# Edge loops in turns of eight visits, with visit table and edge places in SBUF

### What is the reference?

```python
# 0: GCN
out = segment_sum(h[src] * norm[:, None], dst) + b
# 1: gated both ways (a[:, 0] is src, a[:, 1] is dst)
rij, rji = r[a[:, 0]] * e, r[a[:, 1]] * e
out = segment_sum(rij, a[:, 1]) + segment_sum(rji, a[:, 0])
# 2: attention
s = exp(clip(sum(K[src] * Q[dst] / sqrt(DH), -1), -5, 5))
wV, z = segment_sum(V[src] * s, dst), segment_sum(s, dst)
# 3: relational attention with time, type and hyperbolic distance
q_dst, k_src = Q[dst] + rel_q[type], K[src] + rel_k[type] + time_emb @ Wt + bt
logits = alpha * (q_dst . k_src) / sqrt(DH) * decay - (1 - alpha) * beta * |m[src] - m[dst]| * decay
agg = segment_sum((V[src] + rel_v[type]) * softmax_by_dst(logits), dst)
```

### What does the change do?

Turns are of eight visits (`TV = 8`), still with four buffers (`slot(b) = b % 4`); index tiles get eight. The visit table is kept in SBUF as two integer rows that the engines load registers from, eight at a time. The place of each edge in its visit's window is computed once at setup (`net.rel`, and as bf16 rows in DRAM, `rel_rows`). `hot` compares `iota` with it. `pt` is no longer a transposed `hot`: the visit's row of places is broadcast to 128 partitions by a DMA and compared with the partition's number. Building and window adds are shifted by a visit or more across turns.

```diff
-def look_up(net, eng, regs, i):
-    eng.load(regs, net.visits[bass.ds(i * (2 * R), 2 * R)].rearrange("(o a) -> o a", o=1))
+def look_up_units(net, eng, i):
+    regs = visit_registers(net, eng)[0]
+    eng.load(regs, net.unit_tab[0:1, bass.ds(i * TV, TV)])
+def look_up_bases(net, eng, i, lag=0):
+    eng.load(regs, net.base_tab[0:1, bass.ds(i * TV + (TV - lag), TV)])
-def visit_loads(net, eng, i, b, unit, dst, base, base_in, base_used):
-    eng.wait_ge(base_used[b], i)
-    eng.dma_start(dst[:, b, :], net.dst_cols[:, bass.ds(unit * K4, K4)]).then_inc(base_in[b], 16)
-    eng.dma_start(base[:, b:b + 1], bc(net.visit_base[bass.ds(i * R + b, 1)].rearrange("(o a) -> o a", o=1), [P, 1])).then_inc(base_in[b], 16)
+def load_sources(net, eng, i, b, unit, idx, idx_in, got):
+    eng.wait_ge(got[slot(b)], nth(i, 0) * 64)
+    eng.dma_start(idx[:, b, :], net.dram["src_tiles"][:, bass.ds(unit * K4, K4)]).then_inc(idx_in[b], 16)
+def load_places(net, eng, i, b, places, places_in, pt_in):
+    s = slot(b)
+    eng.wait_ge(pt_in[s], nth(i, b))
+    eng.dma_start(places[:, s, :], bc(net.rel_rows[bass.ds(i * TV + b, 1), :], [P, UNIT])).then_inc(places_in[s], 16)
+def build_turned(net, eng, i, b, places, places_in, pt, pt_in, q_in):
+    eng.tensor_scalar(pt[:, s, :], places[:, s, :], net.rank[:, 0:1], None, ALU.is_equal).then_inc(pt_in[s], 1)
-    return eng.scalar_tensor_tensor(out=hot[:, b], in0=bc(net.iota[:, :].unsqueeze(1), [P, K4, P]), scalar=base[:, b:b + 1],
-                                    in1=bc(dst[:, b, :].unsqueeze(2), [P, K4, P]), op0=ALU.add, op1=ALU.is_equal)
+    return eng.tensor_tensor(hot[:, slot(b)], bc(net.iota[:, :].unsqueeze(1), [P, K4, P]),
+                             bc(net.rel[:, bass.ds(i * TV + b, 1), :].rearrange("p v k -> p (v k)").unsqueeze(2), [P, K4, P]), ALU.is_equal)
-        mm = eng.transpose(turned[h][:, k, :], hot[:, b, k, :], ident)
-    eng.activation(pt[:, b], turned[b % len(turned)][:, :, :], ACT.Copy).then_inc(pt_in[b], 1)
...
 edges_gated, gpsimd (pull: gather a visit's rows; push: add them to the tables)
-                for i in turns(eng, n_turns):
-                    for b in range(R):
-                        gather_unit(eng, marks, i, b, xs, x1, idx, idx_in, got)
-                    for b in range(R):
...
+                for b in range(2):
+                    pull(0, b)
+                for i, final in rolling(eng, last_turn(net, eng)):
+                    for b in range(TV):
+                        for visit in later(i, b, 2, final):
+                            pull(*visit)
+                        push(i, b)
 edges_gated, vector (before to_i) and scalar (before total)
-                            eng.wait_ge(tab_added[k], i * (16 * R))
+                            eng.wait_ge(tab_added[k], (i * TV + max(b - 3, 0)) * 16)
...
 edges_gated, edges_attention, edges_relational, sync
-                    visit = look_up(net, eng, regs, i)
-                    for b in range(R):
-                        source_loads(net, eng, i, b, unit, idx, idx_in, got)
-                        visit_loads(net, eng, i, b, unit, dst, base, base_in, hot_in)
...
+                    units, bases = look_up_units(net, eng, i), look_up_bases(net, eng, i)
+                    for b in range(TV):
+                        load_sources(net, eng, i, b, units[b], idx, idx_in, got)
+                    for b in range(TV):
+                        load_places(net, eng, i, b, places, places_in, pt_in)
+...
 edges_weighted, vector
-                for b in range(3):
+                for b in range(2):
                     build(0, b)
                 for i, final in rolling(eng, last_turn(net, eng)):
-                    visit = look_up(net, eng, regs, i)
-                    for b in range(R):
-                        weigh(i, b, visit[b][0])
-                        for visit_later in later(i, b, 3, final):
-                            build(*visit_later)
+                    units = look_up_units(net, eng, i)
+                    for b in range(TV):
+                        weigh(i, b, units[b])
+                        for visit in later(i, b, 2, final):
+                            build(*visit)
```

More of the change, by code:

```diff
@@ L269, in setup, with rows_of, part_rows, slot @@
     net.parts = net.table("parts", (TB, EP), BF16)
[L270 to L273, removed]
+    net.rel_rows = net.table("rel_rows", (VMAX, UNIT), BF16)
+    net.ends = net.table("ends", (2, NU))
+    setup_edges(net)
+    setup_visits(net)
+    setup_degrees(net, x_row, tabs)
+def rows_of(table, lo, n=GC):
+    return table[bass.ds(lo, n), :].rearrange("(t p) d -> p t d", p=P)
+def part_rows(table, g, width):
+    return table[bass.ds(g * GC, GC), :].rearrange("(t p) (c d) -> p t c d", p=P, d=width)
+def slot(b):
+    return b % R
+def nth(i, b):
+    return i * (TV // R) + b // R
+def none_below(n):
+    return max(n, 0) if isinstance(n, int) else n
+def past(i, b, k):
+    return slot((b - k) % R), none_below(i * (TV // R) + (b - k) // R + 1)
+def after(i, b, k):
+    return not isinstance(i, int) or i * TV + b >= k
+def setup_edges(net):
+    nc, dram, ends = net.nc, net.dram, net.ends
     HU = NU // 2
@@ L394, in setup @@
         all3 = n.sb("all3", [P, 3, NU])
[L395 to L398, removed]
-        pb = n.ps("pb", [P, 3, GC])
-        loaded, dve, spread, chunk, chunk_ready, written, marks = (n.sem(s) for s in (
-            "loaded", "dve", "spread", "chunk", "chunk_ready", "written", "marks"))
-        PER = 12
+        v, ge, got = n.sb("v", [P, C]), n.sb("ge", [P, C, NU]), n.sb("got", [P, C, NU])
+        unit, first, base = n.sb("unit", [P, C]), n.sb("first", [P, C]), n.sb("base", [P, C])
+        base0, unit_i = n.sb("base0", [P, 1]), n.sb("unit_i", [P, C], I32)
+        count = n.sb("count", [1, 1], I32)
+        dst_i = n.sb("dst_i", [P, C, UNIT], I32)
+        dst_f = n.sb("dst_f", [P, C, UNIT])
+        rel_b = n.sb("rel_b", [P, C, UNIT], BF16)
+        pb = n.ps("pb", [P, 3, GC])
+        tabs = n.ps("tabs", [1, 2, VMAX])
+        turned = [n.ps(f"turned{c}", [P, K4, P], BF16) for c in range(C)]
+        loaded, dve, spread, table, tabs_in, turned_in, written = (n.sem(s) for s in (
+            "loaded", "dve", "spread", "table", "tabs_in", "turned_in", "written"))
+        got_rows = n.gather_sems("got_rows", 1)[0]
+        every = [P, C, NU]
         with nc.Block() as block:
@@ L409, in _ @@
                 eng.wait_ge(loaded, 48)
+                eng.wait_ge(table, 13 + 2 * C)
+                eng.dma_start(net.rel_rows.rearrange("(c p) e -> p c e", p=P), rel_b[:, :, :]).then_inc(written, 16)
+                eng.wait_ge(written, 16)
+            @block.gpsimd
+            def _(eng):
+                eng.iota(v[:, :], pattern=[[P, C]], base=0, channel_multiplier=1,
+                         allow_small_or_imprecise_dtypes=True).then_inc(dve, 1)
+                eng.wait_ge(table, 13)
+                for c in range(C):
+                    gather(eng, dst_i[:, c, :], dram["dst_turned"], unit_i[:, c:c + 1]).then_inc(got_rows, 16)
             @block.vector
@@ new lines, in _ @@
+                table_steps.done(eng.tensor_tensor(first[:, :], v[:, :], first[:, :], ALU.subtract))
+                table_steps.settle()
+                table_steps.done(eng.tensor_reduce(base[:, :], got[:, :, :], AX, ALU.add))
+                table_steps.settle()
+                table_steps.done(eng.tensor_scalar(base[:, :], base[:, :], base0[:, 0:1], None, ALU.add))
+                table_steps.settle()
+                table_steps.done(eng.scalar_tensor_tensor(out=base[:, :], in0=first[:, :], scalar=float(P), in1=base[:, :],
+                                                          op0=ALU.mult, op1=ALU.add))
@@ new lines, in _ @@
+                table_steps.settle()
+                table_steps.done(eng.tensor_scalar(base[:, :], base[:, :], float(NP - P), None, ALU.min))
+                table_steps.done(eng.tensor_scalar(unit[:, :], unit[:, :], float(NU - 1), None, ALU.min))
+                table_steps.settle()
+                table_steps.done(eng.tensor_copy(unit_i[:, :], unit[:, :]))
+                assert table_steps.n == 13, table_steps.n
+                eng.wait_ge(got_rows, 16 * C)
+                for c in range(C):
+                    table_steps.done(eng.tensor_copy(dst_f[:, c, :], dst_i[:, c, :]))
@@ new lines, in _ @@
+                table_steps.settle()
+                for c in range(C):
+                    table_steps.done(eng.tensor_scalar(rel_b[:, c, :], dst_f[:, c, :], base[:, c:c + 1], None, ALU.subtract))
+                eng.wait_ge(tabs_in, 1)
+                eng.tensor_copy(net.unit_tab[:, :], tabs[:, 0, :])
+                eng.memset(net.base_tab[:, 0:TV], 0)
+                eng.tensor_copy(net.base_tab[:, TV:TV + VMAX], tabs[:, 1, :])
+                for c in range(C):
+                    eng.wait_ge(turned_in, c + 1)
```

(113 more changed lines are left out.)

664 lines of the change are left out of this document (313 added, 351 removed).

### What does the profiler show before the change?

How to read it: one execution, slowest core, us unless ns; L and a number is a source line. 1 busy time by engine, 2 the same in 40 slices (tenths; PEclk the granted TensorE clock), 3 DMA queues, 4 the chain that set the end, 5 groups by cost and what they waited for, 6 DMA issues and landing times. The chain is left out here.

```text
span 8886.2 us, 124219 instructions
## 1 busy us (share of the span) xinstructions
PE 5082.3 (57%) x28457; PEld 3799.4 (43%) x28457; DVE 4338.5 (49%) x9585; ACT 1128.1 (13%) x2476; POOL 5152.5 (58%) x4828
## 2 busy tenths in 40 slices
PE   2588883333333333333366666555999995166656
PEld 1477772333333333333244454323555553055544
DVE  7311114443434333433555555566777776444447
ACT  0111111000000000000111111121111111011112
POOL 0377775788888888888567777404555552022221
PEclk9755555666666666666688888775555555588877
DMA  3122222444444444444444444316777775022210
GB/s 113 39 55 55 55 55 72 96 92 91 85 86 91 90 85 86 91 90 85 109 113 106 105 105 105 77 55 170 201 204 202 201 202 128 12 70 70 69 46 12
DMA packets 1211149, 860.56 MB, mean 97 GB/s; under 512 B 658283, under 2 KB 1025203, under 8 KB 1210155
## 3 DMA queue, kind: packets, MB, share of 16 engines
q0 software_dynamic: 266240, 436.47, 22.5%
q1 hardware_dynamic: 835027, 368.94, 16.8%
q10 hardware_dynamic: 109824, 54.54, 2.1%
HBM read 679.52 MB, written 179.83 MB: 97 GB/s over the span
## 5 line engine op out<-in xcount | busy, mean ns | idle before, releaser
L1088 POOL DMA_INDIRECT tab<-l_total,l_to_i x832 | 1356.9, 1631 | 253.6 <-issue 226.2
L1169 PE MATMUL l_pres<-l_xd,l_same 128*128 128x128 f32 x1664 | 359.5, 383 | 1354.8 <-DVE l_xs L1133 1354.8
L692 POOL DMA_INDIRECT l_ks<-kvm,l_idx x832 | 798.1, 959 | 573.0 <-issue 210.5
L692 POOL DMA_INDIRECT l_kvs<-kv,l_idx x832 | 884.1, 1063 | 384.8 <-issue 224.1
L692 POOL DMA_INDIRECT l_xs<-x,l_idx x832 | 848.6, 1020 | 258.6 <-issue 224.2
L692 POOL DMA_INDIRECT l_msg<-hs,l_idx x832 | 801.4, 963 | 272.5 <-issue 209.2
L1169 PEld LDWEIGHTS l_pres<-l_xd,l_same 128*128 128x128 f32 x1664 | 306.0, 275 | 1398.5 <-DVE l_xs L1133 1398.5
L743 DVE SCALAR_TENSOR_TENSOR l_hot<-iota,l_base,l_dst 128x512 f32<-128x512 f32 x624 | 455.6, 750 | 484.3 <-DMA l_base<-visit_base 254.6
L1871 PE MATMUL l_q<-l_slab,l_pt 128*128 128x256 bf16 x2496 | 682.4, 412 | 0.0
L780 ACT ACTIVATE l_pt<-l_turned 128x512 bf16<-128x512 f32 (+1 forms) x624 | 372.6, 597 | 2321.9 <-PE l_turned L771 1956.3
L771 PE MATMUL l_turned<-ident,l_hot 128*128 128x128 f32 x1664 | 361.4, 373 | 495.9 <-DVE l_hot L756 347.4
(11 more groups left out here) (355 smaller groups left out, 10258.3 us busy)
## 6 DMA issues: line engine op xcount, KB each, us to landing
l_ea<-in_ea SPq DMA_DIRECT2D x208, 256.0 KB, 2.8
l_src_all<-in_src_row SPq DMA_DIRECT2D x208, 256.0 KB, 3.6
v_rows<-l_ks ACTq DMA_DIRECT2D x208, 256.0 KB, 4.0
l_v<-v_rows SPq DMA_DIRECT2D x208, 256.0 KB, 2.7
l_slab<-q_parts SPq DMA_DIRECT2D x416, 96.0 KB, 2.3
l_slab<-x_parts SPq DMA_DIRECT2D x208, 96.0 KB
l_slab<-m_parts SPq DMA_DIRECT2D x208, 96.0 KB
l_base<-visit_base SPq DMA_DIRECT2D x1040, 0.5 KB, 2.7
```

What stands on the lines that cost most here:

```text
L692: return eng.indirect_dma_start(out=out, out_offset=None, in_=table, in_offset=bass.IndirectOffsetOnAxis(ap=idx, axis=0))
L1088: eng.indirect_dma_start(out=tabs[k], out_offset=bass.IndirectOffsetOnAxis(ap=to_i[:, b, k:k + 1], axis=0), in_=total[:, b, k, :], in_offs ...
L1169: mm = eng.matmul(pres[h][:, k, :], same[:, b, k, :], xd[:, b, k, :], start=True, stop=True)
```

### What were the times without the change?

| what | value |
|---|---|
| median of 3 (range) | 8870.83 us (8855.21 to 8886.1) |
| profiled execution, its own time | 8886.1 us |
| its span in the trace | 8886.2 us |
| busy: PE, PEld, DVE, ACT, POOL | 5082.3, 3799.4, 4338.5, 1128.1, 5152.5 us |
| instructions | 124219 |
| first loop's gathers, busy and idle before them (of it "issue") | 801.4 and 272.5 (209.2) us |
| 1555 to 4300 us (second loop): POOL and PE busy, granted clock | 2214.60 and 1026.02 of 2745 us, 0.64 |
| 4500 to 5700 us (third loop): POOL and PE busy, granted clock | 855.07 and 755.74 of 1200 us, 0.86 |
| 6000 to 7300 us (fourth loop): POOL and PE busy, granted clock, DMA share | 722.65 and 1188.06 of 1300 us, 0.50, 0.74 |

### Did it help?

Slower: a run takes 0.8% more time than it did.

The changed kernel takes 8949.33 us (8942.98 to 8954.54), the kernel before 8876.24 us in the same comparison: ratio 1.008, 95% interval 1.0065 to 1.0094. It is slower by 0.8%, 73 us.

A forecast was written before the change was run, and what follows sets the result against it. GpSimd's issue of indirect transfers was taken to pace the first three loops, with TensorE nearly full in the fourth and VectorE waiting in the fifth; savings of 40, 0, 110, 100 and 230 us, setup 0, gave minus 480: 8390 us (8220 to 8610).

The forecast's parts named there:

- Second loop: `edges_gated`, 2717.7 us: at most 61.8 us to win, about 2 us a turn lost to waiting for table additions; sum 0.
- Third loop: `edges_attention`, paced by GpSimd's transfers: most of its 160.7 us of other waiting goes, minus 110 us.
- Fourth loop: `edges_relational`, 1371 us: transposes and their wait cost 157 us; minus 100 taken, as loads stand behind eight index loads.
- First loop: `edges_gcn`, paced by GpSimd issuing transfers: little but issue, minus 40 us.
- Fifth loop: `edges_weighted`: VectorE waits 149.9 + 82.6 us in 104 visits for bases, buffers and the register load; minus 230 us.
- The forecast floor: In `edges_weighted`, TensorE needs about 2.6 us a visit, 550 us in all.
- The rival: Eight-visit loop bodies overflow the instruction store; 130 turns wait some 4 us each, 520 us, ending near 8910 us; slower: 0.04.

### Why was the prediction wrong?

The forecast was 8390 us (8220 to 8610) and the kernel took 8949.3 us. The main cause is the order of one DMA queue. In the changed kernel SyncE issues the index loads of all eight visits of a turn before any other load of the turn, and some of these wait for the last gather of the turn before. The places of the next turn's first visit, which VectorE needs three visits early, sit behind them. In the second loop GpSimd, which sets the pace there, then stands 13.46 us once a turn. With the index loads moved beside each visit's other loads in that loop alone, the kernel took 8617.4 us instead of 8949.3 (332 us less); in the second, third and fourth loops, 8342.8 us (607 us less, 0.940 of the time before). So the parts that were meant to save did save, and one reordering in the same change took more back.

Step by step:

- **Second loop, forecast 0, measured +379 us.** This is the step that failed. The prediction set at most 61.8 us to win against some 2 us a turn lost, since at a turn's start the table additions of the whole last turn must have landed. That wait is there, with 3.8 us a turn (the kernel took 100 us less with it made exact), so it was mis-sized by two. What was missed is the queue order, 332 us. The prediction saw this order, "the place and slab loads stand behind eight index loads", but charged it to the fourth loop alone, where GpSimd has other waiting in any case; the second has the same code, and GpSimd sets its pace. The prediction did not compare, for that loop, how far ahead the load is wanted (three visits) with how late it can be issued (after the last gather of the turn has landed, and that gather runs only two visits ahead). With the order repaired the loop is 57 us above before.
- **Third loop, forecast -110 us, measured +46.** The same order, in a loop again paced by GpSimd. With it repaired the loop fell by 190 us, to 145 us below before: the forecast saving was there and hidden by the loss. 102 us of the 145 are waits of the gathers (384.8 to 283.1 us), as forecast; 43 us are gathers that themselves grew shorter (884.1 to 841.0 us), which was not forecast and is not explained.
- **Fourth loop, forecast -100 us, measured -44.** The deduction for the queue order was made and was too small: 101 us came back with the repair, to 145 us below before. That is close to the 157 us at which the prediction priced the transposes; the transposes alone were not put back.
- **First loop, forecast -40 us, measured +64.** Not foreseen at all. VectorE's one-hot of each visit now starts just ahead of the visit's first gather, which then takes about 1.35 us instead of 0.94. With four one-hots back to back and four window adds behind them, as before, the kernel took 8872.1 us, 77 us less, 75 us of it in the gathers' own time. The loop is then 11 us below before, so the forecast 40 us were not there either.
- **Fifth loop, forecast -230 us, measured -365.** VectorE's stalls were the right place to look, and the size was short. The forecast floor was TensorE at 2.6 us a visit, read from rows with the stalls in them, where the loop's two kinds of matmul took a mean of 331 and 307 ns. In the changed kernel they take 288 and 274 ns and the loop 2.06 us a visit, with a granted clock of 1.00 (2.4 GHz) against 0.85 before, as these windows rows show, before first (length, then PE, PEld, DVE, ACT, POOL busy, clock, DMA share, GB/s):

```profile
7772.00:8558.00 786.00, 535.48 (x3312) 414.35 (x3311) 351.78 (x822) 87.91 (x415) 207.44 (x416) 0.85 0.28 69
```

```profile
8197.00:8625.00 428.00, 426.87 (x3308) 342.99 (x3306) 386.17 (x818) 87.46 (x414) 281.88 (x415) 1.00 0.44 125
```

  A busy time read from a stage that stalls is no floor for the same stage without stalls. As for what gave it: putting table reads from DRAM back alone cost 25 us and one small load a visit alone nothing; both kinds of load, two small ones a visit and one-hots three visits ahead together cost 276 us in turns of four and 339 us in turns of eight. So the gain is not the length of the turn. Which part of the group gives it stays open: the change also took the one-hots from three visits ahead to two, the prediction did not count that, and it was not put back alone. In turns of four 80 us of the gain stay unexplained.
- **The rival, that loop bodies of eight visits would be fetched again each turn.** Its time, 8910 us, came nearer than the forecast's 8390 us, by luck. Its 4 us a turn stood in no row. Instruction queues moved 0.88 MB in the changed kernel and 0.60 MB before, so 2 KB more for each of 130 turns, and even all of it is under 7 KB a turn for some 800 instructions; that speaks against bodies fetched anew each turn (argued from the counts, not tried), and the waits that the runs took away had other causes.
- **The sum.** With the queue order repaired in three loops the kernel took 8342.8 us, near the forecast 8390 us, and that is partly luck: the fifth loop gained 135 us more than forecast, the third and fourth 80 us, while the first and second stood 104 and 60 us above their forecasts.

### What carries over to other kernels?

When loads with different waits share one queue, list for each its earliest possible issue and the moment it is wanted; a load that is wanted early must not stand behind one whose buffer comes free late. Grouping loads by kind over a longer turn turns a wait of one visit into a wait of a turn, and does the most harm where the pacing engine depends on it. And when a stall is found in one of several loops with the same code, price it in each of them.

### What did the runs show of the hardware?

An indirect transfer (gather) and a VectorE comparison of two SBUF operands get in each other's way. In the changed kernel's first loop, from 400 to 1300 us, 161 gathers were issued by GpSimd 0.05 to 0.28 us after the start of such a comparison (0.69 us). They took 1.23 to 1.46 us instead of 0.94, and all ended 1.50 to 1.52 us after the comparison's start, so each stood until the comparison was nearly over and then took its usual time. With the starts moved apart, the first loop's gathers went from 865.9 to 790.7 us busy. The Trainium skill, SBUF — State Buffer, section "Who interferes with whom", says that a VectorE instruction with two SBUF inputs contends with a GpSimd instruction that reads SBUF, which fits, since a gather has its indices there. It also says, of VectorE's two-port modes, that whoever issues first gets the shared pair for the whole instruction and the other fully blocks; the common end of the 161 gathers is what such a block looks like, here with a `tensor_tensor`. One that started inside four back-to-back comparisons took only 1.04 us, which fits, since just the rest of one comparison lay before it. The section also says that a probe saw `tensor_copy` stall DMA but `tensor_tensor` not; for these gathers, which read their indices from SBUF, the measurement decides, and `tensor_tensor` does delay them.

The register load at a turn's start held VectorE 1.05 us from SBUF and 3.2 to 3.6 us from DRAM in the fifth loop.
